# A recommendation tower in 16 batch tiles: layer parts between the last tiles' pair products, low halves made from SBUF operands, ids on ScalarE's queue, and another order of the last layers

### Which function is being tuned?

```python
# 26 embedding tables of 1000 to 125000 rows x 128, ids (2048, 26), bottom (2048, 128), all float32
e = jnp.stack([tbl_k[ids[:, k]] for k in range(26)], axis=1)
all_emb = jnp.concatenate([bottom[:, None, :], e], axis=1)          # (2048, 27, 128)
gram = jnp.einsum('bfd,bgd->bfg', all_emb, all_emb)
z = gram[:, TRIU_I, TRIU_J]                                          # 351 pairs
h = jnp.concatenate([z, bottom], axis=1)                             # (2048, 479)
h = jnp.maximum(h @ W_top1 + b_top1, 0.0)                            # 512
h = jnp.maximum(h @ W_top2 + b_top2, 0.0)                            # 256
y = h @ W_top3                                                       # (2048, 1)
```

### What does the change do?

- The products of tiles 14 and 15 ran without anything between their quarters. Now layer 2 of chunk 5 is cut into three and laid between the quarters of tile 14 (it stood ahead of them), and the second half of layer 1 of chunk 6 between those of tile 15 (it stood ahead of the last two turns).
- For the first six tables ScalarE copied the high half into PSUM, and VectorE subtracted that copy. Now VectorE subtracts the high half in SBUF, as it already did for the other four, and the copies and their semaphore are gone.
- The two first loads of ids go out on ScalarE's queue instead of SyncE's.
- Behind the last products, both halves of layer 1 of chunk 7 stand ahead of the result of chunk 6, and the result of chunk 7 stands between the halves of layer 1 of chunk 8.

```diff
         def last_windows():
             c = LAST - 3
-            steps = turns(NT - 2) + tower_before(NT - 2) + [("gram", NT - 2, 0), ("gram", NT - 2, 1)]
+            steps = turns(NT - 2) + [("gram", NT - 2, 0)] + tower_before(NT - 2) + [("gram", NT - 2, 1)]
             rows = turns(NT - 1)
             steps += rows[:2] + [("y", c, 0)] + rows[2:3]
-            steps += [("hidden1", c + 1, 0), ("hidden1", c + 1, 1)] + rows[3:]
-            steps += [("gram", NT - 1, 0), ("gram", NT - 1, 1)]
-            steps += [("hidden2", c + 1, 0), ("hidden1", c + 2, 0), ("y", c + 1, 0), ("hidden1", c + 2, 1),
-                      ("hidden2", c + 2, 0), ("y", c + 2, 0)]
-            return steps + [("hidden1", LAST, 0), ("hidden1", LAST, 1), ("hidden2", LAST, 0), ("y", LAST, 0)]
+            steps += [("hidden1", c + 1, 0)] + rows[3:]
+            steps += [("gram", NT - 1, 0), ("hidden1", c + 1, 1), ("gram", NT - 1, 1)]
+            steps += [("hidden2", c + 1, 0), ("hidden1", c + 2, 0), ("hidden1", c + 2, 1), ("y", c + 1, 0),
+                      ("hidden2", c + 2, 0)]
+            return steps + [("hidden1", LAST, 0), ("y", c + 2, 0), ("hidden1", LAST, 1), ("hidden2", LAST, 0), ("y", LAST, 0)]
...
         for a, b in zip(STEPS, STEPS[1:]):
-            if a[0] == "gram" and a[2] == 0 and b[0] == "pick":
-                MIDDLE[a[1]] = b[1]
+            if a[0] == "gram" and a[2] == 0:
+                MIDDLE[a[1]] = b
...
         def _(sp):
-            sp.dma_start(idx_all[:], ids).then_inc(ids_in, 16)
-            sp.dma_start(hot_int, hot_ids[0:len(FIRST), 0:3 * P]).then_inc(hot_ids_in, 16)
...
             def make_lo(k):
-                if k < len(FIRST):
-                    dve.wait_ge(hi_shown, k + 1)
-                    hi = workP[0:HP, :, :].rearrange("p b n -> p (b n)")[:, 0:CUT[n] * P]
-                else:
-                    dve.wait_ge(hi_ready, k + 1)
-                    hi = hot_hi[n][:].bitcast(F32).rearrange("p c d -> p (c d)")
+                dve.wait_ge(hi_ready, k + 1)
+                hi = hot_hi[n][:].bitcast(F32).rearrange("p c d -> p (c d)")
...
                 nc.scalar.copy(hot_hi[n][:].rearrange("p c d -> p (c d)"), raw[k]).then_inc(hi_ready, 1)
-                if k >= len(FIRST):
-                    return
-                act.wait_ge(hi_ready, k + 1)
-                if k > 0:
-                    act.wait_ge(lo_ready, k)
-                nc.scalar.copy(workP[0:HP, :, :].rearrange("p b n -> p (b n)")[:, 0:CUT[n] * P],
-                               hot_hi[n][:].bitcast(F32).rearrange("p c d -> p (c d)")).then_inc(hi_shown, 1)
...
+            act.dma_start(idx_all[:], ids).then_inc(ids_in, 16)
+            act.dma_start(hot_int, hot_ids[0:len(FIRST), 0:3 * P]).then_inc(hot_ids_in, 16)
             for k in range(2):
                 make_hi(k)
...
             def tile_products(t):
-                if t not in MIDDLE:
-                    for u in range(2):
-                        for h in range(2):
-                            gram_half(t, u, h)
-                    return
-                p = MIDDLE[t]
-                cuts = [0, 3, 6, CUT[PICKS[p][0]]] if CUT[PICKS[p][0]] == 8 else [0, 3, 7, CUT[PICKS[p][0]]]
+                middle = MIDDLE[t]
+                if middle[0] == "pick":
+                    cuts = [0, 3, 6, 8] if CUT[PICKS[middle[1]][0]] == 8 else [0, 3, 7, 10]
+                else:
+                    cuts = [0, 3, 6, 8]
                 for k in range(4):
                     gram_half(t, k // 2, k % 2)
-                    if k < 3:
-                        pick(p, cuts[k], cuts[k + 1])
+                    if k < 3 and middle[0] == "pick":
+                        pick(middle[1], cuts[k], cuts[k + 1])
+                    elif k < 3:
+                        tower(middle, cuts[k], cuts[k + 1])
...
-            def tower(step):
-                wait_tower(step)
-                for j in range(8):
+            def tower(step, begin=0, end=8):
+                if begin == 0:
+                    wait_tower(step)
+                for j in range(begin, end):
...
-                last.then_inc(work_full, 1)
+                if end == 8:
+                    last.then_inc(work_full, 1)
```

More of the change, by code:

```diff
@@ L174, in dlrm_tower @@
         hi_ready = sem("hi_ready")
-        hi_shown = sem("hi_shown")
         lo_ready = sem("lo_ready")
@@ L717, in _ @@
                 kind, x, y = step
-                if kind == "pick" and x not in MIDDLE.values():
+                if step in MIDDLE.values():
+                    continue
+                if kind == "pick":
                     pick(x)
```

### Where does the old version spend its time?

How to read it: one execution, slowest core, us unless ns; L and a number is a source line. 1 busy time by engine, 2 the same in 40 slices (tenths; PEclk the granted TensorE clock), 3 DMA queues, 4 the chain that set the end, 5 groups by cost and what they waited for, 6 DMA issues and landing times.

```text
span 380.9 us, 12733 instructions
## 1 busy us (share of the span) xinstructions
PE 347.2 (91%) x5762; PEld 291.7 (77%) x5762; DVE 225.4 (59%) x183; ACT 132.8 (35%) x237; POOL 260.2 (68%) x280
## 2 busy tenths in 40 slices
PE   0868796999999999999999999999999999979785
PEld 0857686777788878788778878798889898858675
DVE  4899599888737669368746669356636372110021
ACT  3761454242434225142344215151525061423000
POOL 6777777777777777777777777777777777771000
PEclk9999999899999999999999999999999999989899
DMA  7986237768424643364323743265336432633220
GB/s 204 247 207 153 76 74 203 221 144 196 97 69 95 166 123 106 83 152 146 97 74 89 169 123 103 77 140 138 93 73 149 123 84 57 133 100 61 47 39 0
DMA packets 50030, 45.07 MB, mean 118 GB/s; under 512 B 33927, under 2 KB 40919, under 8 KB 49977
## 3 DMA queue, kind: packets, MB, share of 16 engines
q1 hardware_dynamic: 34126, 17.71, 19.5%
q0 software_dynamic: 8704, 17.84, 18.6%
q10 hardware_dynamic: 7147, 8.71, 8.9%
HBM read 38.04 MB, written 6.20 MB: 116 GB/s over the span
## 4 chain that ended last, share of the span: by engine, by line
PE 81%; DVE 8%; ACT 4%; issue 4%; DMA 3%; SPq 0%; DVEq 0%; ACTq 0%
PE workP L696 23%; PE featP L610 19%; PE featP L611 17%; PE workP L645 14%; PE featP L626 7%; DVE onehot L442 5%; DVE hot_lo L457 3%; DMA w_sb<-table 1%; DMA embT<-table 1%; ACT embT L528 1%; PE workP L708 1%; ACT hot_hi L482 1%; ACT workP L488 1%; ACT embT L512 1%; ACT hotT L504 0%
## 5 line engine op out<-in xcount | busy, mean ns | idle before, releaser
L363 POOL DMA_INDIRECT rows<-table,idx_all x272 | 259.3, 953 | 84.1 <-issue 79.8
L442 DVE TENSOR_TENSOR onehot<-ids_sb,idsP 125x1536 fp32r<-125x1536 int32 (+4 forms) x99 | 168.2, 1749 | 65.8 <-PE featP L611 65.1
L610 PE MATMUL featP<-onehot,hot_hi 125*128 125x512 f32 (+2 forms) x406 | 149.4, 376 | 15.5 <-DVE hot_lo L457 6.6
L611 PE MATMUL featP<-onehot,hot_lo 125*128 125x512 f32 (+2 forms) x406 | 142.0, 358 | 0.0
L610 PEld LDWEIGHTS featP<-onehot,hot_hi 125*128 125x128 f32 x406 | 78.6, 194 | 27.5 <-DVE hot_lo L457 6.9
L611 PEld LDWEIGHTS featP<-onehot,hot_lo 125*128 125x128 f32 x406 | 78.8, 194 | 7.3
L645 PEld LDWEIGHTS workP<-embT 128*32 128x32 f32 x4096 | 46.0, 110 | 29.9 <-issue 26.8
L645 PE MATMUL workP<-embT 128*32 128x27 f32 x4096 | 55.6, 195 | 8.8 <-issue 5.4
L504 ACT COPY hotT<-featP 128x512 f32<-128x512 f32 (+3 forms) x49 | 22.6, 472 | 105.1 <-PE featP L611 98.9
L696 PE MATMUL workP<-zT,w_sb 126*128 126x256 f32 (+1 forms) x216 | 47.5, 355 | 0.0
L512 ACT COPY embT<-featP 128x512 f32<-128x512 f32 x68 | 37.8, 602 | 12.0 <-PE featP L626 12.0
(11 more groups left out here) (34 smaller groups left out, 95.4 us busy)
## 6 DMA issues: line engine op xcount, KB each, us to landing
ids_sb<-hot_ids ACTq DMA_DIRECT2D x23, 256.0 KB
scratch<-gram SPq DMA_DIRECT2D x28, 189.0 KB
rows<-table,idx_all POOLq DMA_INDIRECT x272
zT<-scratch SPq DMA_DIRECT2D x21, 126.0 KB
ids_sb<-hot_ids ACTq DMA_DIRECT2D x7, 192.0 KB
embT<-table SPq DMA_DIRECT2D x2, 560.0 KB
w_sb<-table SPq DMA_DIRECT2D x2, 560.0 KB
botT<-bottom SPq DMA_DIRECT2D x8, 128.0 KB, 5.4
```

What stands on the lines that cost most here:

```text
L363: nc.gpsimd.indirect_dma_start(rows[:, slot, m, :], None, tables[(COLD + HOT)[GROUP * g + m]], bass.IndirectOffsetOnAxis(ap=idx_all[:, k, ...
L442: nc.vector.tensor_tensor(onehot[:, j % 3, 0:hi - lo, 0:cols], sample_ids.unsqueeze(1).to_broadcast([HP, hi - lo, cols]), row_ids[:, lo:hi ...
L610: nc.tensor.matmul(acc, hot_hi[n][:, c, :], columns, start=c == 0, stop=False)
L611: last = nc.tensor.matmul(acc, hot_lo[n][:, c, :], columns, start=False, stop=c == CUT[n] - 1)
```

### How fast was the old version?

| | |
|---|---|
| time, median of 3 | 383.31 us (382.76 to 384.56) |
| the profiled execution's own time | 382.68 us |
| its span | 380.9 us |
| TensorE matmul busy | 347.2 us (91%) |
| GpSimd busy | 260.2 us (68%) |
| VectorE busy | 225.4 us (59%) |
| ScalarE busy | 132.8 us (35%) |
| chain that ended last | PE 81%, DVE 8%, ACT 4%, issue 4%, DMA 3% |
| mean granted TensorE clock | 0.987 |

### What happened to the run time?

Run time went up by 0.9%.

The changed kernel took 386.27 us (median of 5, 384.48 to 387.78) beside 382.76 us for the kernel before in the same comparison: a ratio of 1.009, 95% interval 1.0045 to 1.0134. It is slower by 0.9%, where 0.7% faster was forecast. The profiled execution took 387.78 us with a span of 385.9 us; it is the slowest of the five. Each ratio leaves out the slow executions, those more than 1.5% above the fastest of the same kernel, so it can differ a little from the ratio of the two medians.

A forecast was written before the change was run, and what follows sets the result against it. TensorE's order of work and GpSimd's serial gathers bound the kernel; gains beyond about 4 us slack are lost, last products end at 357.5 us as before, and the end's -2.7 us gives 380.6 us, 8 in 10 between 378.6 and 382.4.

The forecast's parts named there:

- The last gather bounds the new tail: Ahead of the last turns, TensorE's gains far exceed the slack of about 4 us, so it waits about 4 to 5 us.
- The last gather still starts at 344.17 us: On GpSimd, the last gather starts at 344.17 us, waiting only for its own issue, with its rows there near 347 us.
- The opening gives TensorE 2 us: In the opening, VectorE's 2.30 us idle behind the PSUM copy before the first low half goes, giving TensorE some 2 us.
- Closing the gaps in tile 14's products, 2.1 us: Tile 14's products take 6.71 us for 4.63 us busy; layer parts between them close 2.1 us and end the half clock behind.
- The clock falls through the wait for the gather: At the last tile's products, a clock fallen during the stall for the last gather costs perhaps 1.5 us.
- The end gives back 2.7 us: Behind the last products, layer 2's clock gives 1.8 us back and two waits of 0.8 us are partly filled: -2.7 us.
- a way to fail: At the tail, half clock lasting through the last products and last pairs 1 us late would end as no change, 383 us.

### Why was the prediction wrong?

The main cause is the gather stream. GpSimd's 272 gathers run one after another, one each 1.25 us with no wait in between, so whatever delays one delays the last. The new tail (layer parts between the last products, and another order of the last layers) uses up the slack ahead of the last turn (the last gather's rows being turned for the products), and then the lateness of the last gather is lost at the end. Both edits of the opening make it late, 6.3 us together (350.46 us against 344.17). With both undone and the new tail kept the kernel took 380.74 us, a ratio of 0.9949 to the kernel before, against 1.009 for the whole change. With those two undone and only the gathers slowed by idle fills on GpSimd, it was back at 386.56 us.

A second loss lies under the first, on TensorE's own way through the opening. In the changed kernel TensorE reached the turns of tile 14 at 332.01 us, against 327.80 before and 328.66 with both edits undone, and it reached the last turn at 350.45 us. With both edits undone the last turn began at 348.58 us, so gathers on time would have left up to 1.9 us of the loss. With the table loads held back until the ids had landed, TensorE waited for no gather in the tail, and the kernel still took 384.29 us, a ratio of 1.0032 against 0.9949 (had TensorE been on time there, it would have met the last gather, at 347.65 us, instead). How much of this lateness is steady is open: two kernels with the same steps up to tile 14 (the ids first on SyncE's queue, the low halves from SBUF) reached its turns at 331.86 and 329.25 us, the first with a granted clock of 0.79 over 34 to 42 us and the second with 1.00.

Point by point:

- **The last gather bounds the new tail.** Forecast, and right. TensorE waited 2.65 us for it ahead of the last turn, where it had waited for nothing before. The forecast wait was 4 to 5 us; TensorE itself came later than forecast.
- **The last gather still starts at 344.17 us.** This is the step that failed; it started at 350.46 us. The forecast read the time from the profile before and kept it, although the change touched both what the first gather waits for and what runs beside the gathers. It forecast that the last products would end at 357.5 us; they ended at 363.85 us, 6.3 us later, about as much as the gather.
- **Ids on ScalarE's queue.** The forecast gave this no price. The ids were issued as early as before (0.75 us) but landed after 5.3 us instead of 2.2, since the table loads no longer stood behind them. With the tables made to wait for the ids, and the ids still on ScalarE's queue, they landed after 2.1 us. So it is the company of the table loads and not the queue. The Trainium skill, page "DMA: Bandwidth & Descriptors", section "Issuing engines are not separate DMA queues", says that loads from different engines run on the same 16 DMA engines and interleave; the trace agrees, with 5.3 us beside the table loads and 2.1 us without them. Putting the ids back alone brought the ratio from 1.009 to 1.0023.
- **Low halves from SBUF operands.** The forecast counted only the copy that falls away. The subtraction takes as long either way (1.48 us), but a gather beside it does not. In the timelines of VectorE and GpSimd after:

```profile
25.73 1.48 DVE L450 TENSOR_TENSOR hot_lo<-gram,hot_hi 125x1280 fp32r<-125x1280 f32 x1
```

```profile
26.10 1.94 POOL L360 DMA_INDIRECT rows<-table,idx_all  x1 [0.31 <-issue]
...
32.09 1.54 POOL L360 DMA_INDIRECT rows<-table,idx_all  x1 [0.30 <-issue]
```

  and in the kernel before, with the same subtraction from a copy in PSUM:

```profile
25.17 1.48 DVE L457 TENSOR_TENSOR hot_lo<-gram,workP 125x1280 fp32r<-125x1280 f32 x1
```

```profile
25.84 0.94 POOL L363 DMA_INDIRECT rows<-table,idx_all  x1 [0.30 <-issue]
```

  Behind the first gather, those in the first 35 us that run long in the changed kernel (1.09 to 1.94 us) all start during such a subtraction, and together with the later tables' they account for the other 3.1 us. The gather from 26.10 us ended 0.83 us after the subtraction that ran from 25.73 to 27.21 us, and the one from 32.09 us 0.82 us after the subtraction that ran from 31.33 to 32.81 us. A gather that was already running when the subtraction began kept 0.94 us, and so did the one at 10.41 us, issued 0.03 us into it. In all the traces of this case the gathers that start more than 0.03 us into such a subtraction end 0.80 to 0.83 us after it, however early in it they began, but for one between two subtractions that follow on each other. So a gather that falls into one looks as if it stood still until the subtraction was done.

  The kernel before already had the sign, unread: its four last tables are made from SBUF operands, and the gathers beside them took 1.22, 2.11, 1.19 and 1.76 us. Putting the PSUM copies back alone brought the ratio from 1.009 to 1.0009. The Trainium skill, page "SBUF — State Buffer", section "Who interferes with whom", says that a tensor_tensor with both inputs in SBUF contends with GpSimd's reads; the trace agrees so far as every long gather but the first of all starts beside one. The same section reports a probe in which tensor_tensor did not stall DMA, and infers as the reason that it takes only the read interface of the pair shared with GpSimd, while making descriptors needs the write interface; here the gathers, which are DMAs that GpSimd issues, did take up to 1.94 us beside one instead of 0.94, and the measurement decides. No run here separates the shared interface from another cause with the same timing.
- **The opening gives TensorE 2 us.** Wrong; TensorE was later at tile 14, as said above. VectorE did not wait for a copy any more, but for the late ids: its first one-hot began at 7.51 us instead of 4.22, the first subtraction at 10.38 instead of 9.48, and the one-hots behind the sixth table's low half at 32.73 instead of 32.16 us.
- **Closing the gaps in tile 14's products, 2.1 us.** Wrong in size, and hidden behind the gather. From the end of tile 14's turns to the next turns it took 10.1 us before and 9.9 us in the changed kernel: gaps of 0.54 and 0.80 us remain, and a wait of 0.86 us for the last turn's copy, which layer 2 used to cover, came into the open. The lower clock behind them did go: from the next turns to the start of layer 1 it took 3.3 us before, most of it at a clock of 0.50 to 0.52, and 1.9 us after.
- **The clock falls through the wait for the gather.** Right: it was at 1.00 up to the end of the wait, at 0.50 over the 3.40 us from 354.50 us, and the last products took 9.31 us, where 9.0 was forecast. Behind waits of 1.24 and 1.56 us for the last gather it stayed at 1.00, around waits of 2.65, 3.16 and 3.82 us it fell. A long wait is not the only way to it: in the kernel before the clock was at 0.55 from 357.37 us behind products that kept TensorE busy for 3.03 of 5.65 us, with no pause over 1.85 us.
- **The end gives back 2.7 us.** From the last products to the end it took 23.5 us before, 22.05 us in the changed kernel and 21.2 us with the opening edits undone. So 1.5 to 2.3 us. The lower clock over layer 2 went (5.41 to 3.69 us); a wait of 1.67 us ahead of layer 2 of chunk 7, where it was 0.79 us before, took a part of the rest. ScalarE sits in its queue until it may read the last pairs back (at 371.91 us) and copies layer 1's results only then (at 372.80 us).

The idea of the forecast for the tail was sound, but that the tail alone took 380.74 us, beside 380.6 us forecast for the whole, is in part luck. In that kernel the last products began at 349.93 us and not at 348.5, and took 6.85 us at full clock instead of 9.0, so that two errors nearly cancelled; the products and the layer part took 0.65 us less than the 7.5 us reckoned for them (4.0 and 3.5), and the 1.5 us for a fallen clock did not arise there. The forecast named a way to fail, the lower clock over the last products together with the last pairs late by 1 us. Both came in part in the changed kernel: the granted clock was 0.69 over the last products, and the pairs were read back 8.1 us after the last products ended, against 6.6 us before. TensorE did not wait for the pairs themselves, but through ScalarE's queue they made the wait of 1.67 us longer than it had been. That way was priced as no change, so it does not explain the loss; the late gathers do.

### What carries over to other kernels?

A stream that runs back to back from start to end, as the gathers do here, is a second critical path with its own beginning: price every edit at the opening on it, and not only on the engine that leads at the time. Before spending slack at the tail, check that the other edits of the same change leave it there; alone the low halves cost nothing (0.999), with the new tail they cost 0.7% (1.0023 against 0.9949). When the stream is cured, look at what stood behind it: with the tables held back no gather was waited for in the tail, and the kernel was still at 1.0032. Small loads on which an engine starts belong in front of the large ones, and on another engine's queue only if the large ones are held back.

### What did the runs show that was not expected?

- A gather issued beside a subtraction of two SBUF operands on VectorE took up to 1.94 us instead of 0.94 in the opening, and the subtraction no longer than otherwise (1.48 us); later, beside the seventh to tenth table's, it was up to 2.27 us, in the kernel with the fills. The long ones ended 0.8 us after the subtraction, whether they began early or late in it.
- A load of 136 KB that lands after 2.1 us alone takes 5.3 us when loads of 448 and 560 KB are issued on another queue from the same moment on.
- TensorE's clock stayed at 1.00 behind a wait of 1.56 us for the last gather and was at 0.50 to 0.53 behind waits of 2.65 and 3.16 us. With a wait of 3.82 us, in the kernel with the fills, gathers 3.5 us late became 5.0 us of span.
